# A scan mixer's mask-and-offset step on VectorE and its SiLU reciprocal, rewritten in other operations

## The edit

The offset and mask step `(x + c0) * m` becomes two VectorE operations: `x * m`, and then `m * c0 + x`. The sigmoid's denominator `1 / (1 + e)` is no longer made by an addition and a reciprocal on VectorE, but by two ScalarE activations, `Ln(e + 1)` and `Exp(-that)`. The order of the operations is otherwise as it was.

```diff
+        t2_ = S.op("vector", lambda e, xpc=xpc, cc=cc: e.tensor_mul(xpc, xpc, m96k[cc][:]),
+                   reads=[r_m96[cc]], writes=[r_xp[c]], waits=[t1_, t_mke])
         t3_ = S.op("vector", lambda e, xpc=xpc, cc=cc: e.scalar_tensor_tensor(
-                       xpc, xpc, c0_sb[:], m96k[cc][:], ALU.add, ALU.mult),
-                   reads=[r_m96[cc]], writes=[r_xp[c]], waits=[t1_, t_mke, t_c0])
+                       xpc, m96k[cc][:], c0_sb[:], xpc, ALU.mult, ALU.add),
+                   reads=[r_m96[cc]], writes=[r_xp[c]], waits=[t2_, t_c0])
...
         td = S.op("scalar", lambda e, upre=upre: e.activation(
                       bc_a[0:96, :], upre, AF.Exp, scale=-1.0, bias=nconvb_sb[:]),
                   reads=[r_u[pcc]], writes=[r_bca], waits=[tc_, t_nconvb])
-        te = S.op("vector", lambda e: e.tensor_scalar_add(bc_a[0:96, :], bc_a[0:96, :], 1.0),
+        te = S.op("scalar", lambda e: e.activation(bc_a[0:96, :], bc_a[0:96, :],
+                                                   AF.Ln, bias=1.0),
                   writes=[r_bca], waits=[td])
-        tf_ = S.op("vector", lambda e: e.reciprocal(bc_b[0:96, :], bc_a[0:96, :]),
+        tf_ = S.op("scalar", lambda e: e.activation(bc_b[0:96, :], bc_a[0:96, :],
+                                                    AF.Exp, scale=-1.0),
                    reads=[r_bca], writes=[r_bcb], waits=[te])
```

## The program it belongs to

```python
x = layer_norm(feat_patch, ln_w, ln_b) @ in_proj_W.T          # (b, L, 96)
x = conv1d(x, conv_w, window 3, padding 1) + conv_b           # depthwise over L
x = x * sigmoid(x)                                            # SiLU
dbc = x @ x_proj_W.T                                          # 6 + 16 + 16 columns
delta = softplus(dbc[..., :6] @ dt_proj_W.T + dt_proj_b) * 0.001
# x_t = exp(delta A) * x_{t-1} + delta * B * u ;  y_t = sum_n x_t C_t ;  y += u * D
...
shared = (silu(h @ sh_gate.T) * (h @ sh_up.T)) @ sh_down.T    # 2048 -> 8192 -> 2048
```

## Where the time went without the edit

| | before |
|---|---|
| time, median of 3 | 2667.44 us (2666.53 to 2670.16) |
| the profiled execution | 2664.4 us |
| its span, slowest core | 2662.7 us (the cores: 2647.3 to 2662.7) |
| PE busy | 1910.9 us (72%) |
| DVE busy | 434.3 us (16%) |
| ACT busy | 465.6 us (17%) |
| L660 RECIPROCAL 96x512 x4 | 13.4 us |
| L630 SCALAR_TENSOR_TENSOR 96x512 x5 | 3.7 us |
| L658 TENSOR_SCALAR 96x512 x4 | 1.7 us |

### Its profile

How to read it: one execution, slowest core, us unless ns; L and a number is a source line. 1 busy time by engine, 2 the same in 40 slices (tenths; PEclk the granted TensorE clock), 3 DMA queues, 4 the chain that set the end, 5 groups by cost and what they waited for, 6 DMA issues and landing times.

```text
span 2662.7 us, 26840 instructions; the slowest of 8 cores (2647.3 to 2662.7 us)
## 1 busy us (share of the span) xinstructions
PE 1910.9 (72%) x7579; PEld 778.8 (29%) x7719; DVE 434.3 (16%) x584; ACT 465.6 (17%) x802; POOL 366.8 (14%) x416
## 2 busy tenths in 40 slices
PE   4444543443413986899999999999978888889810
PEld 2111110000001432344444444444433333333300
DVE  0554333252562000000000000000000000000045
ACT  3433121232311112111111111111100000000010
POOL 1000000030200210122222222222210000000024
PEclk8565555555555999999999999999989999999955
DMA  6420001021132336444434444334433444334346
GB/s 97 63 32 0 0 0 63 1 74 53 48 123 51 64 72 151 79 80 79 73 72 78 79 80 77 71 74 80 80 73 86 95 95 95 78 87 89 72 160 226
DMA packets 67530, 203.23 MB, mean 76 GB/s; under 512 B 7420, under 2 KB 17789, under 8 KB 63302
## 3 DMA queue, kind: packets, MB, share of 16 engines
q0 software_dynamic: 40912, 132.88, 27.7%
q10 hardware_dynamic: 16128, 46.14, 4.9%
q1 hardware_dynamic: 10358, 22.48, 2.5%
HBM read 292.41 MB, written 33.55 MB: 122 GB/s over the span
## 4 chain that ended last, share of the span: by engine, by line
PE 67%; DVE 11%; DMA 9%; issue 7%; ACT 4%; POOL 1%; DVEq 0%; ACTq 0%; POOLq 0%; SPq 0%
PE pb L1116 17%; PE pb L1125 17%; PE pb L1173 5%; PE pb L1170 5%; PE pb L1188 4%; PE pb L1185 4%; PE pb L1031 2%; PE pb L1040 2%; DVE s_xs L732 2%; PE pb L743 2%; DMA s_rdbuf<-Wrd 2%; DMA s_epf<-f_stash 2%; PE pb L1073 1%; DMA s_xhalf<-xT 1%; DVE s_dBu L728 1%
## 5 line engine op out<-in xcount | busy, mean ns | idle before, releaser
L1116 PE MATMUL pb<-s_z,s_gbuf 128*128 128x512 bf16 x2007 | 462.3, 381 | 15.2 <-DMA s_ubuf<-Wu 13.0
L1125 PE MATMUL pb<-s_z,s_ubuf 128*128 128x512 bf16 x2007 | 459.9, 379 | 2.2
L1116 PEld LDWEIGHTS pb<-s_z,s_gbuf 128*128 128x128 bf16 x2048 | 200.9, 98 | 256.8 <-issue 16.8
L1202 DVE TENSOR_TENSOR s_fstg<-pb,s_frbuf 128x512 f32<-128x512 f32 x32 | 20.6, 686 | 1538.7 <-PE pb L1188 1538.7
L1125 PEld LDWEIGHTS pb<-s_z,s_ubuf 128*128 128x128 bf16 x2048 | 200.4, 98 | 241.6
L1137 POOL TENSOR_TENSOR s_h<-s_gs,s_us 128x512 bf16<-128x512 bf16 x128 | 147.2, 1150 | 678.8 <-ACT s_us L1134 678.8
L1170 PE MATMUL pb<-s_h,s_dbuf 128*128 128x512 bf16 x490 | 201.1, 410 | 16.5 <-issue 16.2
L1173 PE MATMUL pb<-s_h,s_dbuf 128*128 128x512 bf16 x512 | 209.1, 408 | 1.7 <-PE pb L1223 0.3
L1188 PE MATMUL pb<-s_h,s_dbuf 128*128 128x512 bf16 x512 | 194.0, 379 | 1.1
L1185 PE MATMUL pb<-s_h,s_dbuf 128*128 128x512 bf16 x492 | 186.4, 379 | 4.1 <-PE pb L1173 4.1
L1131 ACT ACTIVATE s_gs<-pb 128x512 bf16<-128x512 f32 x128 | 76.4, 597 | 379.1 <-PE pb L1116 379.1
(11 more groups left out here) (192 smaller groups left out, 1517.7 us busy)
## 6 DMA issues: line engine op xcount, KB each, us to landing
s_gbuf<-Wg POOLq DMA_DIRECT2D x64, 512.0 KB, 5.1
s_ubuf<-Wu POOLq DMA_DIRECT2D x64, 512.0 KB, 7.0
s_dbuf<-Wd POOLq DMA_DIRECT2D x32, 1024.0 KB, 8.4
s_xcb<-xT POOLq DMA_DIRECT2D x5, 2048.0 KB, 17.9
s_xhalf<-xT SPq DMA_DIRECT2D x2, 4096.0 KB, 16.1
x_stash<-s_x2t ACTq DMA_DIRECT2D x32, 256.0 KB, 2.0
fr_stash<-s_frstg ACTq DMA_DIRECT2D x16, 512.0 KB, 5.3
s_frbuf<-fr_stash ACTq DMA_DIRECT2D x16, 512.0 KB, 7.5
```

The lines of the kernel that those rows point to most:

```text
L1116: i2 = e.matmul(pb[bg][:, :], gbuf[ib][:, 128 * k:128 * (k + 1)], z4_sb[:, 1024 * k + hof:1024 * k + hof + 512], start=(k == 0), stop=(k = ...
L1125: i2 = e.matmul(pb[bu][:, :], ubuf[ib][:, 128 * k:128 * (k + 1)], z4_sb[:, 1024 * k + hof:1024 * k + hof + 512], start=(k == 0), stop=(k = ...
```

## Forecast, written ahead of the run

The prediction took the mixer's serial chain between engines, not throughput, to bound the kernel where the change acts. From 2667.4 us, -9.8 (sigmoid) and +3.2 (mask product) gave -6.6 us, so 2661 us, range 2655 to 2666.

## On the chip

New time over old: 0.9976, so close to no change.

| | before | after |
|---|---|---|
| time, median of 25 runs each | 2667.06 us | 2662.01 us |
| ratio of the times, 95% interval | | 0.9976 (0.9967 to 0.9985) |
| the profiled execution | 2664.4 us | 2657.8 us |
| its span, slowest core | 2662.7 us | 2656.2 us |
| DVE busy | 434.3 us | 421.6 us |

The kernel became 0.24% faster: 6.4 us of 2667, with 4.0 to 8.8 us by the interval. The medians are taken over all runs, some of which one die's lower granted clock made slow, while the ratio compares only runs without that, so 6.4 us is not the 5.05 us between the medians. The 0.2% that the forecast named as its bound, 5.3 us, lies inside the interval; the range from 0.15% to 0.33% leaves no doubt that it is faster, only some that it is so by more than 0.2%.

What follows compares the result with a forecast made beforehand.

Steps and rivals of the forecast that it cites:

- The 0.2% that the forecast named as its bound: Whole kernel: the bound that the predicted gain of 0.25% of 2667.4 us lay near; chance of no difference 0.34.
- The chain has no slack: Mixer between projection and scan: each microsecond added or taken reaches the end, four times, once per chunk through the convolution.
- The sigmoid is worth 9.8 us: Mixer, Exp to the product using the reciprocal: 4.80 us becomes 2.35, gaining 2.45 us per chunk, 9.8 in all.
- The mask's extra product costs 3.2 us: Mixer's mask step: an added VectorE product of 0.80 us lies on the chain in four of five chunks, 3.2 us.
- The one way to a slower kernel that was named: Eight added ScalarE activations each wait 1.5 us for a change of function, 12 us, ending at 2673; slower had chance 0.04.
- the 6.6 forecast: Whole kernel: -9.8 us for the sigmoid and +3.2 us for the mask product sum to -6.6 us.

## Looking back

### Why the prediction was right

The change is faster because it takes a 3.35 us reciprocal, and the addition before it, out of a serial chain that nothing overlaps, four times, and puts two ScalarE activations of 0.63 us in their place. That stretch fell from 4.80 to 2.39 us, 9.7 us over four chunks. The added VectorE product gives 3.2 us of it back. With only the sigmoid's part changed, the kernel took 12.5 us less (7.7 to 17.6).

Point by point:

- **The chain has no slack.** The prediction said that every microsecond in this part of the mixer reaches the end. This held: with the reciprocal made four times in the kernel before, the mixer grew by 40.7 us and the whole time by 42 (37 to 47).
- **The sigmoid is worth 9.8 us.** It put the new stretch at 2.35 us, with 0.72 us from one activation to the next and 0.2 for the hop back. The trace has 0.81 and 0.78 us between activations and 0.17 for the hop, 2.33 to 2.39 us for the stretch, and 9.7 us in all. With this part alone changed, the kernel ran at 0.9953 of the time before (0.9934 to 0.9971).
- **The mask's extra product costs 3.2 us, in four of five chunks.** The piece grew by 0.80 us in each of the four. In the first chunk no growth is seen: from its first matmul to the second chunk's is 26.4 us before and after, as medians of cores that spread from 25.4 to 27.3.
- **Changing between Exp and Ln costs next to nothing.** The one way to a slower kernel that was named, a wait of 1.5 us at each added activation (a figure that came from no row), did not appear: Exp, Ln and Exp follow each other within 0.81 and 0.78 us. It could be read ahead of time from the softplus, where the same pair ran 0.72 us apart. The Trainium skill, in "ScalarE: Activation LUTs", section "Table sets: the hidden batching unit", lists one set that holds both exp and ln; by that rule the pair needs no load in between, and this trace agrees.
- **What the sum left out.** The prediction counted the two edited pieces and took the rest as fixed. But operations that the edit does not touch became 2.1 us shorter in the mixer, so its stretch fell by 8.6 us and not by 6.5. In the chunk where this is largest (1.7 us), TensorE's granted clock over the first 6 us went from 0.54 to 0.75, and the first 16 matmuls from 6.30 to 5.07 us. This belongs to how a chunk's length lies against the clock: when two more copies of the mask product brought that length back to the old one, with the new operations left in, the clock fell back to 0.53 and the gain was gone on six of eight cores (346.0 us for these pieces as the median, 346.2 before the change, 344.1 with it). On the other two, with the same instructions, the clock rose earlier and the mixer was 3.1 and 3.5 us shorter than on those six. The Trainium skill, in "TensorE: Matmul & The Clock Gate", section "What's actually happening", states that the gate's timing runs on its own and does not restart with a kernel; two cores of one execution that differ by 3.5 us with the same instructions agree with that, though no run here shows it by itself.

The whole time fell by 6.4 us (4.0 to 8.8), close to the 6.6 forecast, and the mixer's 8.6 us lie inside the interval too. Whether part of the 2.1 us is given back behind the mixer stays open: that part took 2213.1 us before and 2216.2 after as medians of one execution each, but it spreads over 8 to 14 us between the cores of one execution, and its medians in four other kernels with the same instructions there run from 2211.3 to 2216.4. So that 6.4 lies this near to 6.6 may be luck, and it is no evidence that the clock's share was zero.

### What to carry to other kernels

In a serial chain, cost an edit as start-to-start time from the producer before it to the consumer behind it, hops included, and look in the same trace for a pair of the same operations to price the replacement: here that gave 2.35 us for a measured 2.39. Weigh the two halves of a change apart, since one may be paying for the other: the sigmoid's part alone took the mixer to 368.5 us, the whole change only to 372.2. And where short bursts of matmuls alternate with idle time, let the range hold a couple of microseconds for the clock in either direction, and check an unexplained gain by giving the loop its old length back.

### What the runs showed of the hardware

- A VectorE reciprocal of 96x512 in float32 took 3.35 us, where a product of two tensors of that size took 0.69 and an addition of a constant 0.42. Three more in a row took 10.25 us, so each repeat costs as much as the first. No other size was run, so how the time grows with the tile is not shown.
- ScalarE's Exp and Ln of the same tile took 0.63 us each, so 1/(1+e) as Exp(-Ln(1+e)) costs 1.26 us of engine time against 3.77 for the addition and the reciprocal.
- In the same execution of the same program, cores differ in when the granted clock rises within a chunk (2.5 and 5.6 us after its first matmul), and the same 16 matmuls took 4.82 or 6.38 us. Over the four chunks it came to 3.5 us (377.4 against 380.9), more than half of what the change as a whole was worth.
